# TensorE's recurrence program: a loop of six pairs written out for all thirty

### What is the reference?

```python
q, k, v = x @ Wq, x @ Wk, x @ Wv            # each (b, s, 16, 16)
fg = sigmoid(x @ Wf + bf)
def step(state, inp):                        # over the 128 tokens
    qt, kt, vt, gt = inp
    state = state * gt[..., None] + vt[..., None] * kt[..., None, :]
    return state, einsum('bhij,bhj->bhi', state, qt)
```

### What does the change do?

The loop over turns on TensorE becomes an ordinary Python loop, so that all 30 pairs are emitted one behind the other. Slots and semaphore values, which came from the loop's register, become constants; the calls and their order stay. No other engine's program is edited.

```diff
-    TURNS = 6
...
-                with pe.Fori(0, (NP - 2) // TURNS) as j:
-                    for u in range(TURNS):
-                        p, s = TURNS * j + 1 + u, (1 + u) % 2
-                        pieces(p, s, TURNS // 2 * j + (1 + u) // 2, True, True, True)
-                        products(p + 1, p, 1 - s, s, True, True)
+                for p in range(1, NP - 1):
+                    pieces(p, p % 2, p // 2, True, True, True)
+                    products(p + 1, p, 1 - p % 2, p % 2, True, True)
```

### Where does the old version spend its time?

The page is one execution under the profiler, slowest core; times in us unless marked ns, Lnnn a source line. Parts: engine busy times, 40 slices in busy tenths (PEclk is TensorE's granted clock), DMA queues, the critical chain, the costliest instruction groups (busy, mean ns, idle before and its releaser), DMA issues. The chain is left out here.

```text
span 2118.7 us, 72804 instructions
## 1 busy us (share of the span) xinstructions
PE 1970.2 (93%) x29431; PEld 1348.3 (64%) x29431; DVE 1558.1 (74%) x2810; ACT 1265.3 (60%) x2047; POOL 316.3 (15%) x324
## 2 busy tenths in 40 slices
PE   7999999999999879999999999999799988799798
PEld 4666666666666667777777777777555433344687
DVE  6777767777777757677767767776545599998887
ACT  4454454454455346766776676667477666688564
POOL 1111211210100111111111111111000033200011
PEclk9999999999999889999999999999899999999999
DMA  4010010010110011100110011000034588689574
GB/s 120 23 33 23 24 32 23 25 31 23 28 28 23 18 51 32 45 30 30 31 44 30 30 42 33 30 30 30 2 149 178 208 312 311 238 337 424 196 263 156
DMA packets 87528, 196.81 MB, mean 93 GB/s; under 512 B 11059, under 2 KB 64566, under 8 KB 87350
## 3 DMA queue, kind: packets, MB, share of 16 engines
q1 hardware_dynamic: 87350, 194.03, 25.8%
HBM read 108.01 MB, written 85.98 MB: 92 GB/s over the span
## 5 line engine op out<-in xcount | busy, mean ns | idle before, releaser
L1349 PE MATMUL ff_twin<-ff_xq,w_uh 128*128 (+1 forms) x1152 | 346.6, 383 | 31.0 <-DVE ff_top L1732 26.5
L1349 PEld LDWEIGHTS ff_twin<-ff_xq,w_uh 128*128 128x128 f16 x1152 | 110.2, 98 | 176.5 <-issue 34.3
L1349 PE MATMUL ff_twin<-ff_xq,w_ul 128*128 (+1 forms) x576 | 219.8, 382 | 0.0
L545 ACT ACTIVATE x<-rec_e,rec_hidden 128x512 f32<-128x512 f32 x256 | 155.8, 701 | 35.5 <-PE rec_e L380 35.5
L1127 DVE TENSOR_REDUCE mneg<-att_s 128x4 f32<-128x512 f32 x256 | 158.9, 682 | 19.3 <-PE att_s L902 18.5
L661 DVE TENSOR_TENSOR x<-rec_x,rec_until 128x512 f32<-128x512 f32 x256 | 158.6, 680 | 17.9 <-PE rec_x L364 17.9
L392 PE MATMUL rec_x<-x 32*32 32x64 f32 x8192 | 146.7, 218 | 17.3 <-DVE x L661 10.4
L392 PEld LDWEIGHTS rec_x<-x 32*32 32x32 f32 x8192 | 125.6, 107 | 53.5 <-issue 53.2
L1030 ACT ACTIVATE att_e<-att_s 128x512 f32<-128x512 f32 x256 | 132.2, 604 | 37.2 <-PE att_s L922 37.2
L349 PE MATMUL rec_f<-rec_xT,w_rec 128*128 128x256 f32 x512 | 136.6, 400 | 0.9 <-ACT rec_v L527 0.9
L341 PE MATMUL rec_f<-w_rec,rec_xT 128*128 128x512 f32 x256 | 128.6, 625 | 6.2 <-DVEq L594 5.1
(11 more groups left out here) (251 smaller groups left out, 4429.8 us busy)
## 6 DMA issues: line engine op xcount, KB each, us to landing
raw_scratch<-ff_out SPq DMA_DIRECT2D x32, 768.0 KB, 3.2
ff_in<-raw_scratch SPq DMA_DIRECT2D x32, 768.0 KB, 5.9
gate_scratch<-ff_out SPq DMA_DIRECT2D x28, 768.0 KB, 3.6
ff_in<-gate_scratch SPq DMA_DIRECT2D x28, 768.0 KB, 9.8
product_scratch<-ff_out SPq DMA_DIRECT2D x28, 768.0 KB, 9.4
ff_out<-product_scratch SPq DMA_DIRECT2D x28, 768.0 KB, 6.1
att_x<-in_x SPq DMA_DIRECT2D x32, 256.0 KB, 2.7
att_ctx<-in_ctx SPq DMA_DIRECT2D x32, 256.0 KB, 2.9
```

The source lines that it names most:

```text
L545: A.activation(out, E[(s + k) % 2][:], ACT.Exp, bias=hidden[:, asks, r:r + 1] if r < NR else 0.0, scale=-1.0 if asks else 1.0).then_inc(q[ ...
L1349: m = T.matmul(bank_[:], weights(wp, kc, a, c), tile[:, xp, kc], start=(i == 0), stop=(i == len(terms) - 1))
```

### How fast was the old version?

| what | before |
| --- | --- |
| time, median of 3 (lowest to highest) | 2122.64 us (2120.15 to 2123.76) |
| profiled execution: its time, its span | 2120.45 us, 2118.7 us |
| TensorE busy in the span | 1970.2 us (93%), 29431 matmuls |
| VectorE, ScalarE, GpSimd busy | 74%, 60%, 15% |
| instruction queue (q8) over the span | 2.64 MB in 161 packets |

### What happened to the run time?

About level: a run takes 0.33% less time than it did.

The kernel takes 2115.53 us (median of 7 runs, 2113.36 to 2117.7) against 2123.18 us before (median of 7, 2120.15 to 2127.2): 7.65 us less. The ratio is 0.9967, with a 95% interval of 0.9956 to 0.9978, so the gain is clear but smaller than the 12.6 us forecast, and the time lies just above the range.

A forecast was written before the change was run, and what follows sets the result against it. TensorE was taken to bound the recurrence, with its saving let through in full to the kernel: 2122.6 - 12.6 (four times 3.14 us) = 2110.0 us, range 2105 to 2114.5 us.

The forecast's parts named there:

- The cause of the gain: TensorE's six-pair loop: removing four back branches, where TensorE stands still at each turn's end, saves 12.6 us.
- The naming of the wait: Behind TensorE's back branch: about 1.7 us of the 1.81 us gap is branch and following code, although VectorE is named releaser.
- The term that was mis-sized: TensorE's recurrence: first pass, 132.15 us, shows straight code; later six periods average 135.29 us; four times 3.14 is 12.6 us.
- The danger named for the other side: TensorE's straight code: loading falls behind, each of 30 pairs meets a 1.0 us gap, giving 2140 us; slower chance 0.04.

### Why was the prediction wrong in size?

It forecast 2110.0 us, a gain of 12.6 us, with a range of 2105 to 2114.5 us. The kernel took 2115.53 us against 2123.18 us.

- **The cause of the gain was right.** TensorE stood still behind each of the four back branches of its six-pair loop. The four periods that hold a branch last 98.65 us, against 4 x 22.22 = 88.88 us for four mean periods of straight code: 9.77 us less. With two pairs in a turn, hence 14 back branches in place of 4, the 30 periods took 26.1 us more and the kernel 2147.05 us. The register arithmetic that became constants was worth nothing: periods with neither branch nor stall last 21.85 us with registers and 21.86 us with constants.
- **The naming of the wait was right.** The profile put the gap down to VectorE, but products of the same kind started 0.83 us after VectorE began their input inside a turn and 2.49 us after it behind a branch. In the straight code that gap is gone: at the place of the first branch they started 0.79 us after VectorE began.
- **The term that was mis-sized is straight code itself.** The forecast took the loop's first pass, 132.15 us for six pairs, as the cost of straight code, and held that this pass already had its share of the gaps from loading code. That step failed. In the new kernel six pairs take 133.33 us on average, 133.61 us already in the first six. Over 30 pairs that is 5 x (133.33 - 132.15) = 5.9 us, and 12.6 - 5.9 = 6.7 us is what the recurrence gained in the trace: 673.32 us became 666.63 us.
- **Why straight code is dearer.** TensorE's code arrives in blocks of 256 instructions. In the dense runs of small products (64 products and 64 weight loads in 1.0 us) a block can be used up before the next is ready, and TensorE waits. All 17 stalls over 0.12 us stand at a block's border, 1.26 to 1.51 us after the packet with the new block's code landed. Of 54 blocks used up in under 3.8 us, 16 ended in such a stall; of 65 that lasted 4.5 us or more, none did. A pair has 1070 instructions, so the borders move by 46 instructions from pair to pair, and the stalls move with them; 10.4 of the 10.8 us that the 30 periods lose against clean ones are lost around the borders. With the recurrence's data traffic cut from 14.96 MB to 0.81 MB the stalls stayed, at 666.2 us for the 30 periods. Pairs that start 51 to 159 instructions into a block lose 0.01 us each, those at 160 to 255 lose 0.63 us. A run with 64 more matmul calls ahead of the program put in 256 instructions, a whole block, so the borders kept their places and so did the stalls: it repeats the measurement (665.23 us) and says nothing of another alignment. What makes the packet of one block start later than that of another stays open: it started 2.1 and 1.9 us after the entry of the block before in two cases that stalled, and 0.75 and 0.74 us after it in two that did not.
- **Why the first pass misled.** Its six pairs of 1086 to 1089 instructions started 248, 57, 119, 182, 244 and 51 instructions into a block, and only the fourth and fifth lost much, 0.65 and 0.43 us over 21.86 us: 1.0 us in all. Straight code at alignments all over the block loses 10.8 us over 30 pairs, 2.2 us per six. Part of this is chance: the first six pairs of straight code took 133.61 us in the trace after, 132.21 us with the 256 instructions ahead and 133.17 us with little data. The loop's body lay at one place in the code, so every turn had its borders at the same products: a stall stood before the same instruction of the body, 6523 instructions on each time, in all five turns (0.38, 0.66, 0.98, 0.93 and 0.41 us; why it was longer in some turns stays open). The loop's 26 periods without a branch took 574.67 us, and 26 mean periods of straight code take 577.7 us. So 3.1 us of the 9.8 us from the branches were given back. By the two other traces of straight code, 665.23 and 666.20 us for the 30 periods, it would be 1.9 and 2.7 us.
- **The danger named for the other side was real but small.** It priced late code at 1.0 us for every pair, 30 us in all. It is 10.8 / 30 = 0.36 us per pair, and most of this was there before: the loop's 26 periods without a branch took about 6.5 us more than 26 clean ones.

The main cause of the measured time, then: four branch stalls taken away (9.8 us), less about 3.1 us for code blocks that come late at alignments which the loop did not meet. That is 6.7 us in the recurrence, beside 7.65 us (4.7 to 9.3 us by the interval) for the whole kernel.

Behind the four branches TensorE stood idle for 1.81 to 2.17 us, and one code packet ran between each branch and the products behind it. The Trainium skill, "Runtime: NRT & Kernel Launch", section "Instruction fetch mechanics", says that a taken branch to code outside the loaded window waits for that code; the trace agrees. In straight code 108 of the 125 borders in the 30 periods passed without a stall over 0.12 us, but the losses around the borders still came to 10.4 us. The Trainium skill says in the same section that crossing a 16 KiB border is mostly hidden; the trace agrees by count, and the measurement gives the price of the rest.

### What carries over to other kernels?

Where a stretch is bound by TensorE and its loop is longer than what stays loaded, price the back branch by periods with and without it (here 2.4 to 2.8 us each), not by the engine that the profile names. Straight code isn't free of fetching: take its cost from many periods at different alignments and from more than one run, not from one pass, and look for stalls that recur every 256 instructions in runs of very small products. If there are some, the sizes and places of those runs are what to look at next; that was not tried here.

### What was not expected of the hardware?

- TensorE can outrun its own code. Blocks that began with a stall did so 2.86 to 4.38 us after the block before was entered, while 128 instructions of a dense run need 1.0 us. Their code packets took only 0.9 to 1.7 us; the rest lies before them (0.3 to 2.1 us from the entry of the block before) and behind them (1.26 to 1.51 us from landing to the first instruction).
- The Trainium skill, "Runtime: NRT & Kernel Launch", section "Instruction fetch mechanics", reasons that fetching is hidden because instructions are issued more slowly than code is loaded. For these runs of products the trace shows otherwise: a packet took less time (0.9 to 1.7 us) than the shortest block (2.3 us), but with the time before and behind it 17 of 125 blocks came late.
- The whole body of the loop, 6523 instructions or 25.5 blocks, was fetched anew in each turn, with 27 code packets from one branch to the next: the kernel before moved 161 code packets and the straight one, with five times as many pairs written out, 153.
- A branch's gap was once followed by a lower clock: behind one of the four, after 2.17 us of idle time, the granted clock averaged 0.54 over 308 to 311 us, close to the lower of its two levels (1.2 of 2.4 GHz). That period lasted 25.44 us, 1.0 us more than the three others with a branch (24.36 to 24.43 us). In the straight kernel the granted clock was 1.00 over 36 to 704 us.
